# Where ScalarE copies the projected queries, and in which order three heads are turned, in a fused attention and LoRA kernel

## The edit

ScalarE's copy of the projected queries (`queries(g2)`) moves from ahead of head 2's exponentials to behind the copy of O's high part, in steps 1 to 61. The probabilities are turned, copied and subtracted in the order of heads 1, 0, 2 instead of 0, 1, 2 on TensorE, ScalarE and VectorE, in all steps but the first; the counts that are waited for follow that order.

```diff
+TURNS = (1, 0, 2)
...
+        def turn_number(s, h):
+
+            return TURNS.index(h) + 1 if s > 0 and h in TURNS else h + 1
...
                 if has(s + off):
+                    if freed is d_pt and nth <= REP:
+                        nth = turn_number(s + off, nth - 1)
                     wait(pe, freed, s + off, per, nth)
...
             def probs(s, h):
 
-                wait(act, pe_t, s, 4, h + 1)
+                wait(act, pe_t, s, 4, turn_number(s, h))
...
-                if has(g2):
-                    queries(g2)
                 if has(s) and s >= G - HB + 1:
                     final_turn(s - (G - HB + 1))
...
                     nc.scalar.activation(o_hi[:], bank("O"), ACT.Copy).then_inc(a_o, 1)
+                if has(g2):
+                    queries(g2)
                 if has(s):
 
                     values(s)
-                    probs(s, 0)
-                    probs(s, 1)
-                    probs(s, 2)
+                    for h in TURNS:
+                        probs(s, h)
...
             def probs(s, h):
-                wait(dve, a_pt, s, 5, h + 1)
+                wait(dve, a_pt, s, 5, turn_number(s, h))
...
                     rowmax(s, 3)
-                    probs(s, 0)
-                    probs(s, 1)
-                    probs(s, 2)
+                    for h in TURNS:
+                        probs(s, h)
...
                     scores(s, 3)
-                    turn_probs(s, 0)
-                    turn_probs(s, 1)
-                    turn_probs(s, 2)
+                    for h in TURNS:
+                        turn_probs(s, h)
```

## The program it belongs to

```python
q = rope(rmsnorm(x @ Wq.T)); k = rope(rmsnorm(x @ Wk.T)); v = x @ Wv.T
k_all = concat([k_cache[block_table], k]); v_all = concat([v_cache[block_table], v])
scores = einsum('bqhd,bkhd->bhqk', q, repeat(k_all, 4)) * SCALE     # masked by cache length
probs = softmax(scores)
o = einsum('bhqk,bkhd->bqhd', probs, repeat(v_all, 4))
x = x + o.reshape(bsz, seqlen, HQ * D) @ Wo.T
x = x + x @ W.T + SCALING * lora(x, top-2 gates, A, B)
```

## Baseline

| | |
|---|---|
| median of 3 runs | 1154.88 us (1154.5 to 1155.11) |
| profiled execution | 1157.93 us, span 1156.1 us |
| mean granted TensorE clock | 0.999 of full speed |
| busy: TensorE, ScalarE, VectorE, GpSimd | 1144.5, 927.9, 907.1, 550.3 us |
| chain that ended last, by engine | PE 91%, ACT 3%, DVE 2%, issue 2% |

### Profiler output for the unedited kernel

One profiled execution on the slowest core, in us unless ns is written; L12 is line 12 of the kernel. 1 busy time (PEld: TensorE's weight loads), 2 busy tenths in 40 slices (PEclk: granted clock), 3 DMA queues, 4 the chain that ended last, 5 costly groups with the idle time before them and its releaser, 6 DMA issues.

```text
span 1156.1 us, 23349 instructions
## 1 busy us (share of the span) xinstructions
PE 1144.5 (99%) x6960; PEld 1030.6 (89%) x6960; DVE 907.1 (78%) x1883; ACT 927.9 (80%) x1833; POOL 550.3 (48%) x573
## 2 busy tenths in 40 slices
PE   8999999999999999999999999999999999999998
PEld 7888988989999998998998999899899899899997
DVE  8977788777778778777777877877877777777756
ACT  6887888888888888888888888888888888887751
POOL 5766766454444445345445444444534544544400
PEclk9999999999999999999999999999999999999999
DMA  7514322122223223222222322222222222221001
GB/s 244 166 61 138 102 88 96 58 88 80 77 87 93 65 87 90 68 87 88 86 72 87 94 63 87 92 66 88 89 69 86 87 84 71 85 81 53 23 1 73
DMA packets 86733, 98.31 MB, mean 85 GB/s; under 512 B 18768, under 2 KB 65744, under 8 KB 86480
## 3 DMA queue, kind: packets, MB, share of 16 engines
q1 hardware_dynamic: 84016, 90.40, 25.6%
q0 software_dynamic: 2304, 6.29, 1.7%
q10 hardware_dynamic: 288, 0.13, 0.0%
HBM read 90.45 MB, written 6.29 MB: 84 GB/s over the span
## 4 chain that ended last, share of the span: by engine, by line
PE 91%; ACT 3%; DVE 2%; issue 2%; DMA 0%; SPq 0%; POOL 0%; ACTq 0%; DVEq 0%; POOLq 0%
PE ps_s L1386 19%; PE ps_w L327 18%; PE ps_w L328 18%; PE ps_w L329 18%; PE ps_w L1397 9%; PE ps_w L1365 2%; PE ps_w L1406 2%; PE ps_w L1372 2%; ACT ps L679 1%; PE ps_s L1306 1%; DVE m L934 1%; PE ps_s L1340 1%; ACT ps L685 0%; DMA m<-wqkv 0%; DVE o_lo L858 0%
## 5 line engine op out<-in xcount | busy, mean ns | idle before, releaser
L685 ACT ACTIVATE ps<-ps,recip 128x640 f32<-128x640 f32 x256 | 213.3, 834 | 61.9 <-DVE recip L965 61.6
L858 DVE TENSOR_TENSOR pt_lo<-ps_w,pt_hi 128x512 fp32r<-128x512 f32 x322 | 204.4, 684 | 56.3 <-ACT pt_hi L690 53.4
L679 ACT ACTIVATE ps<-ps,negmax 128x640 f32<-128x640 f32 x256 | 213.3, 833 | 25.1 <-DVE negmax L958 24.0
L958 DVE CUSTOM_DVE_ANT_0 ps<-ps_s,mask 128x640 f32<-128x640 f32 x256 | 209.7, 820 | 8.0 <-issue 2.7
L507 POOL TENSOR_SCALAR meansq<-sumsq 128x5 f32<-128x5 f32 x63 | 12.8, 203 | 394.8 <-DVE sumsq L925 392.7
L690 ACT ACTIVATE pt_hi<-ps_w 128x512 fp32r<-128x512 f32 x256 | 139.5, 600 | 73.1 <-PE ps_w L1397 70.2
L327 PE MATMUL ps_w<-w_hi,xt_hi 128*128 128x512 f32 (+1 forms) x496 | 172.1, 347 | 0.0
L328 PE MATMUL ps_w<-w_lo,xt_hi 128*128 128x512 f32 (+1 forms) x496 | 167.3, 337 | 0.0
L329 PE MATMUL ps_w<-w_hi,xt_lo 128*128 128x512 f32 (+1 forms) x496 | 167.3, 337 | 0.0
L1397 PE MATMUL ps_w<-cst,ps 128*128 128x128 f32 x1024 | 133.2, 273 | 0.3 <-DVE qt_lo L858 0.2
L515 POOL TENSOR_TENSOR rot<-u,cos 128x640 f32<-128x640 f32 x63 | 100.6, 1597 | 66.2 <-DVE u L980 66.2
(11 more groups left out here) (186 smaller groups left out, 2640.4 us busy)
## 6 DMA issues: line engine op xcount, KB each, us to landing
kv_raw<-kv SPq DMA_DIRECT2D x832, 32.0 KB, 1.6
xt_hi<-xsplit SPq DMA_DIRECT2D x56, 256.0 KB
xt_lo<-xsplit SPq DMA_DIRECT2D x56, 256.0 KB
w_raw<-wqkv SPq DMA_DIRECT2D x56, 192.0 KB, 3.4
wo_raw<-wo SPq DMA_DIRECT2D x56, 128.0 KB, 3.3
y<-xT SPq DMA_DIRECT2D x8, 256.0 KB, 3.1
y<-x SPq DMA_DIRECT2D x8, 256.0 KB
out<-y SPq DMA_DIRECT2D x8, 256.0 KB, 2.2
```

The costliest lines, as they stand in the source:

```text
L679: nc.scalar.activation(ps[:, h, :], ps[:, h, :], ACT.Exp, bias=negmax[:, s % 2, h:h + 1], scale=-1.0, accum_out=rowsum[:, s % 2, h:h + 1]) ...
L685: nc.scalar.activation(ps[:, h, :], ps[:, h, :], ACT.Copy, scale=recip[:, s % 2, h:h + 1]).then_inc(a_norm, 1)
L858: return nc.vector.tensor_tensor(out_ap, full, hi.bitcast(F32), ALU.subtract)
L958: nc.vector.tensor_tensor_reduce(out=halves(ps[:, h, :]), in0=ps_s[:, h % 2, :, 0:KH], in1=halves(mask[:, s % B, :]), scale=-SCALE, scalar ...
```

## A guess before measuring

The prediction took TensorE to bound the kernel's middle, so any new stall is paid in full: 0.08 us of lateness plus about 0.03 us of passage, 0.11 us in 61 steps, 6.7 us. Forecast 1161.5 us, range 1155 to 1169 us.

## Timing with the edit

New time over old: 1.008, so slower.

The changed kernel takes 1164.36 us (1163.71 to 1164.79), the kernel before 1154.99 us in the same comparison: 9.4 us slower, ratio 1.008 with a 95% interval of 1.0068 to 1.0093.

The account below looks back on a forecast made before the run.

Parts of the forecast that it names:

- forecast of slower: Whole kernel: predicted 1161.5 us, with a chance of 0.72 for slower.
- TensorE bounds the steps: Middle of the kernel: TensorE busy 99% of the span, so ScalarE's earlier work has almost nothing to give back.
- The query copy comes a little too late for head 0: Turns, steps 1 to 61: copy ends at about 630.43, head 0's loads due at about 630.35, 0.08 us too late.
- The passage from ScalarE's end to TensorE's start: Wait ahead of head 0's turns: a semaphore's passage of about 0.03 us, taken from ScalarE's copy of O to VectorE's start.
- A late load taken as an equally late step: Each moved step: lateness of 0.08 us and passage of about 0.03 us charged in full, an estimated 0.11 us per step.
- The sum of 6.7 us: Steps 1 to 61: 61 x 0.11 = 6.7 us added, giving 1161.5 us.
- Nothing charged for ScalarE's later copies: ScalarE's later work per step: shifts by 0.49 us, taken up by the idle 1.16 us ahead of head 3's copy.
- The rival: Head 0's loads due later, head 1's turns cover the copy: 1154.5 us; chances 0.22 within 0.2%, 0.06 faster.

## Afterwards

### Why the forecast of slower was right, and which term was too small

The main cause of the 9.4 us is a wait of TensorE in every step. Head 0's turned probabilities lie in the PSUM bank of the projected queries, so their first turn must wait until ScalarE has copied the queries out. With that copy behind the copy of O, it ended about 0.09 us after the weight load of head 0 was due, and the load went on another 0.11 us later; a step grew from 17.05 to 17.21 us, and 61 steps make 9.8 us. Four runs hold it: with the copy moved and head 0 still turned first the kernel took 1189.8 us; with head 1 ahead of it, the change itself, 1164.36; with head 0 last 1156.06; with the order changed and the copy left in its place 1154.98, against 1154.83 before. One wait, uncovered, covered by four turns and covered by eight.

- **TensorE bounds the steps, so ScalarE's freed time gives nothing back: right.** The idle time ahead of the copy of O grew from 0.25 to 0.57 us, and the run with the order alone and the run with head 0 last, neither of which stalls in its steps of 17.05 us, are at 1.0001 and 1.001 of the time before.
- **The query copy comes a little too late for head 0, although head 1's turns cover for it: right.** The forecast put the copy's end 0.08 us behind the time when head 0's load is due; it was about 0.09 us. The copy ended at 633.00. Head 1's four loads ended at 632.94; one takes 0.14 us and they begin 0.11 us apart (twelve took 1.38 us before), so the next was due at about 632.94 - 0.14 + 0.11 = 632.91.
- **The passage from ScalarE's end to TensorE's start, estimated at 0.03 us: the term that was mis-sized.** It measured 0.11 us, in the changed kernel (633.00 to 633.11) and in the kernel with head 0 first (646.48 to 646.59). The 0.03 us was read between ScalarE and VectorE. A weight load of TensorE doesn't always take 0.11 us either: in the first step of the kernel before, a load that waits for one ScalarE copy and for nothing else begins 0.05 us behind it.

```profile
34.63 0.40 ACT L650 ACTIVATE raw<-ps_w 128x256 f32<-128x256 f32 x1
35.08 0.20 PEld L1406 LDWEIGHTS ps_w<-cst,ps 128*128 128x128 f32 x2 [0.43 <-ACT raw L650]
```

  Head 0's first load has two waits, for its normalised probabilities and for the query copy. In the trace of the changed kernel the wait for the copy is an instruction of its own, ahead of the load, and such instructions have a record of 51 ns (shortest, median, longest):

```profile
L255 PEldq EVENT_SEMAPHORE  x631: 51/51/4149, 11.8 to 1134.3; - x158
```

  That it makes up the rest of the 0.11 us fits these numbers, but no run took it away. Head 0's load was so 0.20 us late, not 0.11.
- **A late load taken as an equally late step: not quite.** Of the 0.20 us the step lost 0.16, and of the 0.67 us with head 0 first it lost 0.57 to 0.58. In the kernel before, the first load of the turns begins 0.14 us ahead of its matmul; with head 0 first the first matmul began 0.03 us behind its load. The Trainium skill, "TensorE: Matmul & The Clock Gate", section "Architectural detail: the array is 16× 32×32, not 1× 128×128", says that a matmul can begin before its weight load has ended and that TensorE's queue can pull loads ahead of matmuls in flight; the traces agree, with 0.03 us between the starts of a load of 0.14 us and its matmul in the stalled step, and 0.14 us of lead for the first turn in the kernel before.
- **The sum of 6.7 us (1161.5 us) against 9.4 measured (1164.36 us).** The errors go against each other: 0.08 us more of passage and 0.01 more of lateness, less 0.04 that the lead of the loads took up, make 0.16 us a step in place of 0.11.
- **Nothing charged for ScalarE's later copies: right, but not for the reason given.** With head 0 last they are as late as in the change, and the kernel is 1.2 us (ratio 1.0 to 1.0019) above before. The forecast had the 0.49 us taken up by ScalarE's idle 1.16 us ahead of head 3's copy; with head 0 last that idle time was still 1.12 us. Most of the delay was gone earlier: the copy of the turned queries (`qt_hi`) began 5.39 us behind the start of the copy of O before (634.75 against 629.36) and 5.46 us with head 0 last (650.16 against 644.70), and the 0.17 us of idle time ahead of it were used up.
- **The rival, that head 1's turns cover the copy and the time is 1154.5 us, fell** by about 0.2 us a step; with two heads ahead, the cover is complete.

### What to carry to other kernels

When a copy that frees a buffer is moved later, find the next user of that buffer in the order of the engine that is the bottleneck, and compare the copy's end plus the passage, measured at a wait of the same kind, with the time that user's first load is due: 0.2 us too late, once a step, was 0.8% here. Reordering work to cover a wait helps by about the length of what is put ahead: four turns of 0.11 us brought 0.57 us down to 0.16, and eight took it away. A busy share of 99% before and after says nothing of such a wait; read the gaps between weight loads and the length of a step.

### What the runs showed of the hardware that was not expected

VectorE's busy time rose from 907.1 to 930.6 us with no more work. Of the 23.5 us, 18.9 are in one product, `m` (rotated sine part), whose records add up to 103.9 and 122.8 us. Here it is in one step of before and then of after, with GpSimd's product `rot` beside it:

```profile
627.59 1.57 POOL L515 TENSOR_TENSOR rot<-u,cos 128x640 f32<-128x640 f32 x1 [0.94 <-DVE u L980]
628.16 1.68 DVE L934 TENSOR_TENSOR m<-u,sin 128x640 f32<-128x640 f32 x1
```

```profile
630.14 1.57 POOL L522 TENSOR_TENSOR rot<-u,cos 128x640 f32<-128x640 f32 x1 [0.94 <-DVE u L986]
630.39 1.99 DVE L940 TENSOR_TENSOR m<-u,sin 128x640 f32<-128x640 f32 x1
```

After, `m` starts 0.25 us behind `rot` instead of 0.57, and it ends at the same distance from the end of `rot`: 0.68 us before (629.84 against 629.16) and 0.67 us after (632.38 against 631.71). Starting 0.32 us earlier made it 0.31 us longer, so the time gained brought it no nearer its end while `rot` ran, and the record counts the standing as busy. The Trainium skill, "SBUF — State Buffer", section "Who interferes with whom", says that a VectorE instruction with two inputs in SBUF and a GpSimd instruction that reads SBUF contend for a shared port pair, and that the second to issue is blocked for the whole of the first; the traces agree, with those 0.68 and 0.67 us. It cost no time: the kernel with head 0 last has VectorE at 930.4 us and is within 0.2% of before.
